# Top-k routing taken out of its own phase: half of the list found beside attention, half beside the first feed-forward pass

## The chip, the cores and the metric

The kernel runs on one core of one Trainium2 chip. The metric is the device time of one execution in microseconds; lower is better. Before the change it is 2995.66 us, the median of three runs (2990.07 to 3000.16).

## What is computed

One transformer block on x of 4096 tokens by 1024 channels, all in float32. The attention part has no sum over tokens: per token, 16 query heads meet 8 key and value heads through random sine and cosine features. Then a layer norm and a residual give x1. The second part routes: a router weight scores every token, and only the best half of the tokens goes through the feed-forward network.

```
x1  = x + layernorm(attention(layernorm(x)))
n   = layernorm(x1)
scores = n @ w_r + b_r                     # one number for each of 4096 tokens
idx = top_k(scores, 2048)                  # keep = 2048; ties go to the earlier token
y[idx] = gelu(n[idx] @ w1 + b1) @ w2 + b2  # 1024 -> 4096 -> 1024; other tokens get 0
out = x1 + layernorm(y)
```

## The kernel before

The program is three blocks one behind the other, with a barrier between: `attention_phase`, `route_phase`, `ffn_phase`. Inside a block every engine has a program of its own, written out by hand, and engines meet by semaphores alone; each engine takes its instructions strictly in order. Nearly every large product is done three times on halves (`split_passes`: hi x hi, hi x lo, lo x hi), so that float32 accuracy comes out of the faster matmul type.

**Attention.** After the projections, a loop over 32 tiles of 128 tokens, written out (t = 0 to 33), ends the block. TensorE in step t: `scores_of(t)`, `output(t-1, 0)` (24 products of 512 columns), `context_of(t)`, `output(t-1, 1)` (24 more). VectorE in step t: `mask(t)`, the output bias and statistics of tile t-1 (`add_bias`, L662 to L671), `context_low(t)`, `route(t-2)` (statistics of the finished x1 tile and its raw score, L681 to L685). GpSimd makes 1/sqrt of the variance (`scale_of`) and adds the residual; SyncE stores x1. After the last tile, the scores of all tokens are scaled at once: VectorE L716, GpSimd L548 and L550 (a power over 128x32), VectorE L718 to L722; SyncE stores scores and scales to DRAM. The next block starts when these stores and those of x1 have landed.

**Routing.** `route_phase` loads scores and three tables, turns scores into integers that sort alike, and finds the 2048th largest, 4 bits at a time in 8 rounds. A round is some small VectorE operations, a 128x512 compare (L1078), a 128x512 sum (L1080), and one TensorE product with a matrix of ones that adds over the 128 lanes (L1133). Ties are ranked by three products (L1138 to L1140), the chosen tokens are ranked likewise, and one-hot matrices (L1117, 4 pieces of 128x1024) and 32 products (L1144) write the list `chosen`. `chosen_at` is the place of the same token in the table of scales.

**Feed-forward.** Two passes over 1024 chosen tokens each (`hf` 0 and 1; 8 tiles of 128). A pass walks w1 and w2 in 16 chunks of 256 hidden units, each in 2 steps of 512 tokens: 32 steps a pass. TensorE in step s: `first` of step s+1 (48 products into `h_ps`), `second` of step s (48 products, in 8 groups j = 0 to 7, into 4 banks `o_ps`; group j waits for the add of group j-4). VectorE in step s: two weight pieces (`low_piece`, L1431), the low half of the activations (`low_h`, L1436), then 8 adds into the accumulator `acc` in SBUF (`add`, L1443). Each of the 4 pieces of a chunk goes through one single buffer `raw`: SyncE loads it (512 KB, L1310), ScalarE rounds it (L1537), VectorE takes the rest, and only then the next load goes out. `per_pass` runs the steps in a hardware loop of 4 steps an iteration, with the first and last pieces of a pass written out.

At the start of the first pass GpSimd gathers the 8 tiles of x1 into `acc` and their scales with indirect DMAs, then gathers the scales of the second pass's 8 tiles, then fills `acc` with the second bias (`set_acc`, L1357, twice 2048 KB, each once the four tiles that lay there are transposed), then gathers three x1 tiles of the second pass (`rows`) and residual rows (`res`).

Of the kernel before, what the change touches and what calls it, by code (L numbers as in the profile page):

```python
# [28 lines left out]

ROUND = 1.5 * 2.0 ** 23  # L30
# [4 lines left out]
def attention_phase(nc, x, w_qkv_t, b_qk, identity, head_sums, cos_t, sin_t, features, phase, v_bias, w_o_t, own_token, o_bias,  # L35
                    router, router_bias, h_scratch, norm_scratch, feat_scratch, v_scratch, out, score_out, scale_out):
# [33 lines left out]
    XR = 4  # L70
    BLOCK_DMAS = 1 + SUBS * KV_HEADS
    assert SUBS == HALVES == 2 and SUB * KV_HEADS == HEAD

    with ExitStack() as ctx:
# [60 lines left out]
        sb("past_spreads", [P, (1 + SPREADS) * TOK_BLOCK])  # L135
        scores = sb("scores", [P, tiles])
# [8 lines left out]
        att_ps = [[ps(f"att_ps{b}{r}", [P, 4 * P]) for r in range(2)] for b in range(2)]  # L145
# [60 lines left out]
        score_step = sem("m_score_step")  # L206
        score_stored = sem("m_score_stored")

        v_rows = v_scratch.rearrange("(b n c t) (g d) -> b c g t n d", n=GROUPS, c=SUBS, t=SUB, d=HEAD)
# [106 lines left out]
        def _(sp):  # L316
# [149 lines left out]
            for t in range(tiles + 2):  # L466
                if t == 0:
                    sp.wait_ge(mm_done, ALL)
                    sp.dma_start(bo[:], o_bias).then_inc(bo_in, 16)
                for g in tail_at(t):  # L470
                    slot(g)
                if t == 0:
                    load_router()
                    load_block(1)
                if t + 2 < tiles:
                    load_k(t + 2)
                if t >= 2:
                    store_x1(t - 2)
                if t % TILES == 0 and 0 < t < tiles - TILES:
                    load_block(t // TILES + 1)  # L480
                if 1 <= t <= XR:
                    load_x(t - 1)
                if 3 <= t and t - 3 + XR < tiles:
                    load_x(t - 3 + XR)
            sp.wait_ge(score_step, 5)
            sp.dma_start(score_out, scores[:]).then_inc(score_stored, 16)
            sp.dma_start(scale_out.rearrange("(p n) c -> p n c", p=P), scales[:]).then_inc(score_stored, 16)
            for t in range(tiles - XR, tiles):
                sp.wait_ge(x1_stored[t % XR], 16 * (t // XR + 1))
            sp.wait_ge(score_stored, 32)  # L490

        @block.gpsimd
        def _(pool):
# [28 lines left out]

            def residual(t):
# [15 lines left out]
            for t in range(tiles):  # L539
                if t == 0:  # L540
                    for g in tail_at(1):
                        slot(g)
                scale_of(t)
# [3 lines left out]
            pool.wait_ge(score_step, 1)  # L547
            nc.gpsimd.tensor_scalar(variances[:], moments2[:, :, 1], LN_EPS, None, ALU.add).then_inc(score_step, 1)  # L548
            pool.wait_ge(score_step, 2)
            nc.gpsimd.tensor_tensor(scales[:, :, 0], variances[:], neg_half.to_broadcast([P, tiles]), ALU.pow).then_inc(score_step, 1)  # L550

        @block.vector
        def _(dve):
# [82 lines left out]
            def mask(t):  # L636
# [3 lines left out]
                for r in range(2):  # L640
                    src = att_ps[t % 2][r][:].rearrange("p (nh t a) -> p nh t a", t=PAIRS, a=2)
# [31 lines left out]
            def route(t):  # L673
# [6 lines left out]
                for c in range(HALVES):  # L680
# [5 lines left out]
                                               op0=ALU.subtract, op1=ALU.mult, accum_out=scores[:, at:at + 1]).then_inc(scored, 1)  # L686
# [11 lines left out]
            for t in range(tiles + 2):  # L698
                if t < tiles:
                    mask(t)  # L700
                if t == 0:
# [3 lines left out]
                if t < tiles:  # L705
                    for c in range(SUBS):
                        context_low(t, c)
                if t >= 2:
                    route(t - 2)
                if 0 < t <= tiles:  # L710
                    add_bias(t - 1, 1)
                if t:
                    for g in tail_at(t):
                        slot(g)
            dve.wait_ge(scored, tiles)
            nc.vector.tensor_copy(variances[:], moments2[:, :, 1]).then_inc(score_step, 1)  # L716
            dve.wait_ge(score_step, 3)
            nc.vector.scalar_tensor_tensor(out=scales[:, :, 1], in0=moments2[:, :, 0], scalar=-1.0, in1=scales[:, :, 0],  # L718
                                           op0=ALU.mult, op1=ALU.mult)
            nc.vector.tensor_tensor(scores[:], scores[:], scales[:, :, 0], ALU.mult).then_inc(score_step, 1)  # L720
            dve.wait_ge(score_step, 4)
            nc.vector.tensor_scalar(scores[:], scores[:], br[:], None, ALU.add).then_inc(score_step, 1)  # L722
# [108 lines left out]
        def _(pe):  # L831
# [77 lines left out]
            def scores_of(t):  # L909

                bk, first = t // TILES, t % TILES * P
                if t == 1:
                    pe.wait_ge(roped, QK - 1)
                if t >= 2:
                    pe.wait_ge(masked, t - 1)
# [3 lines left out]
                for n in range(PER_TILE):  # L919
                    for c in range(SUBS):  # L920
                        m = SUBS * n + c
                        tok = slice(first + m * SUB, first + (m + 1) * SUB)
                        for r in range(2):
                            half = slice(r * HEAD, (r + 1) * HEAD)
                            last = nc.tensor.matmul(att_ps[t % 2][r][c * HEAD:(c + 1) * HEAD, n * HEAD:(n + 1) * HEAD],
# [38 lines left out]
            for t in range(tiles + 1):  # L964
                if t < tiles:
                    scores_of(t)
                if t == 0:
                    for g in tail_at(t):
                        slot(g)
                if t:  # L970
                    output(t - 1, 0)
                if t < tiles:
                    context_of(t)
                if t:
                    output(t - 1, 1)

def route_phase(nc, score_in, order_masks, token_ids, count_up, chosen, chosen_at, keep):

    lanes, per_lane = score_in.shape
    tokens = lanes * per_lane
    slots_a = keep // P
    SIGN = -2 ** 31
    DIGIT = 4
    VALUES = 2 ** DIGIT
    ROUNDS = 32 // DIGIT  # L990
    ABOVE = 2.0 * VALUES
    HOT_PIECES = 4
    PIECE = per_lane // HOT_PIECES

    with ExitStack() as ctx:
        sb = lambda n, s, d=F32: ctx.enter_context(nc.sbuf_tensor("r_" + n, s, d))
        ps = lambda n, s: ctx.enter_context(nc.psum_tensor("r_" + n, s, F32))
        sem = lambda n: ctx.enter_context(nc.semaphore("r_" + n))
        own = sb("own", [P, per_lane])
        masks = sb("masks", [P, 4, P])  # L1000
        ids = sb("ids", [P, per_lane])
        up = sb("up", [P, P])
        flip = sb("flip", [P, per_lane], I32)
        key = sb("key", [P, per_lane], I32)
        digit_i = sb("digit_i", [P, ROUNDS, per_lane], I32)
        digit = sb("digit", [P, ROUNDS, per_lane])
        alive = sb("alive", [P, per_lane])
        higher = sb("higher", [P, per_lane])
        rank = sb("rank", [P, per_lane])
        at_least = sb("at_least", [P, VALUES, per_lane])  # L1010
        lane_count = sb("lane_count", [P, VALUES])
        enough = sb("enough", [P, VALUES])
        best = sb("best", [P, 1])
        ones = sb("ones", [P, per_lane])
        over = sb("over", [P, per_lane])
        tie = sb("tie", [P, per_lane])
        incl = sb("incl", [P, per_lane])
        excl = sb("excl", [P, per_lane])
        total = sb("total", [P, per_lane])
        n_over = sb("n_over", [P, 1])  # L1020
        need = sb("need", [P, 1])
        sel = sb("sel", [P, per_lane])
        slot_i = sb("slot_i", [P, per_lane], I32)
        part_i = sb("part_i", [P, 2, per_lane], I32)
        part = sb("part", [P, 2, per_lane])
        picked = sb("picked", [P, per_lane])
        place = sb("place", [P, 2, slots_a], I32)
        hot_b = sb("hot_b", [P, per_lane, P], F32R)
        in_a = sb("in_a", [P, per_lane, slots_a])
        hot_a = sb("hot_a", [P, per_lane, slots_a], F32R)  # L1030
        rank_ps = ps("rank_ps", [P, per_lane])
        over_ps = ps("over_ps", [P, 1])
        count_ps = ps("count_ps", [P, VALUES])
        chosen_ps = ps("chosen_ps", [P, slots_a])

        loaded = sem("loaded")
        step = sem("step")
        counted = sem("counted")
        totalled = sem("totalled")
        rank_ready = sem("rank_ready")  # L1040
        ranked = sem("ranked")
        over_ready = sem("over_ready")
        over_summed = sem("over_summed")
        hot_ready = sem("hot_ready")
        listed = sem("listed")
        block = ctx.enter_context(nc.Block())

        @block.sync
        def _(sp):
            for dst, src in ((own, score_in), (masks, order_masks), (ids, token_ids), (up, count_up)):  # L1050
                sp.dma_start(dst[:], src).then_inc(loaded, 16)

        @block.vector
        def _(dve):
            done = [0]

            def link(instruction):

                done[0] += 1
                instruction.then_inc(step, 1)  # L1060
                dve.wait_ge(step, done[0])

            dve.wait_ge(loaded, 16 * 4)
            nc.vector.memset(ones[:], 1.0)
            nc.vector.memset(alive[:], 1.0)
            link(nc.vector.memset(higher[:], 0.0))

            link(nc.vector.tensor_scalar(flip[:], own[:].bitcast(I32), 31, SIGN, ALU.arith_shift_right, ALU.bitwise_or))
            link(nc.vector.tensor_tensor(key[:], own[:].bitcast(I32), flip[:], ALU.bitwise_xor))
# [700 lines left out]
```

## Time and profile before

| what | value |
|---|---|
| runs | 3000.16, 2990.07, 2995.66 us; median 2995.66 |
| profiled execution | 2997.84 us; its span from first to last instruction 2996.1 us |
| mean granted TensorE clock | 0.964 of full |
| TensorE products | 2802.2 us busy, 94% of the span |
| TensorE weight loads | 2196.8 us, 73% (they overlap the products) |
| VectorE | 1671.1 us, 56% |
| ScalarE | 811.4 us, 27% |
| GpSimd | 424.4 us, 14% |

In the rows, PE is TensorE, PEld its weight loads, DVE VectorE, ACT ScalarE, POOL GpSimd, SP SyncE, and a q behind a name is that engine's DMA issuing. Times are microseconds from the start of the span. Products are pipelined: one of 512 columns shows 0.39 us, while the next starts 0.23 us after it. L numbers are lines of the kernel before.

### The profile page before, as it was taken

The numbers are of one execution on the slowest core, as the hardware profiler recorded it, in microseconds if no ns is written. First come the engines' busy times: TensorE is split into PE (matmuls) and PEld (weight loads), VectorE is DVE, ScalarE is ACT, GpSimd is POOL, SyncE is SP. The second block draws the span as 40 slices with busy tenths as digits, with TensorE's granted clock in tenths as the row PEclk, the third lists the DMA queues.
The fourth block names the chain that finished last, engine by engine and source line by source line (L and its number), as shares of the span: only waits on it lengthen the run. The fifth ranks groups of instructions, "written<-read, shape, count | busy, mean of one in ns | idle before, by whom it ended". The sixth has DMA issues, their size and how long they took to land. (4 is left out here: it accounts for less than half of the span.)

```text
span 2996.1 us, 41492 instructions
## 1 busy us (share of the span) xinstructions
PE 2802.2 (94%) x15870; PEld 2196.8 (73%) x15870; DVE 1671.1 (56%) x2374; ACT 811.4 (27%) x1114; POOL 424.4 (14%) x452
## 2 busy tenths in 40 slices
PE   7999999999996999998289999999988999999995
PEld 6777776666664778886268888888866888888884
DVE  6887776777776566666434443444444344444434
ACT  3333334344343222221131212122232222212121
POOL 0222221111111222222220000000024000000003
PEclk9999999999997999999589999999998999999997
DMA  6566633445465766772141111111125111111112
GB/s 216 191 233 205 201 125 124 159 156 165 156 177 157 189 169 170 179 181 73 62 163 49 49 42 56 42 51 47 49 90 198 55 43 49 49 49 49 43 41 78
DMA packets 226985, 342.98 MB, mean 114 GB/s; under 512 B 52065, under 2 KB 118113, under 8 KB 226849
## 3 DMA queue, kind: packets, MB, share of 16 engines
q1 hardware_dynamic: 212128, 298.12, 33.3%
q0 software_dynamic: 9536, 33.58, 3.1%
q10 hardware_dynamic: 5184, 9.44, 1.0%
q8 instruction: 90, 1.47, 0.2%
q14 instruction: 47, 0.38, 0.0%
HBM read 248.34 MB, written 92.72 MB: 114 GB/s over the span
## 5 line engine op out<-in xcount | busy, mean ns | idle before, releaser
L1443 DVE TENSOR_TENSOR f_acc<-f_o_ps,f_acc 128x512 f32<-128x512 f32 x512 | 346.3, 688 | 243.7 <-PE f_o_ps L1665 243.7
L1647 PE MATMUL f_h_ps<-f_xt_hi,f_w_hi 128*128 128x512 f32 x1024 | 403.2, 394 | 13.7 <-DVE f_xt_lo L1450 13.7
L1665 PE MATMUL f_o_ps<-f_w_hi,f_h_hi 128*128 128x512 f32 x1024 | 401.6, 392 | 15.1 <-DVE f_acc L1443 15.1
L1647 PE MATMUL f_h_ps<-f_xt_lo,f_w_hi 128*128 128x512 f32 x1024 | 401.3, 392 | 0.0
L1647 PE MATMUL f_h_ps<-f_xt_hi,f_w_lo 128*128 128x512 f32 x1024 | 400.9, 392 | 0.0
L1665 PE MATMUL f_o_ps<-f_w_lo,f_h_hi 128*128 128x512 f32 x1024 | 400.7, 391 | 0.0
L1665 PE MATMUL f_o_ps<-f_w_hi,f_h_lo 128*128 128x512 f32 x1024 | 400.4, 391 | 0.0
L1537 ACT ACTIVATE f_w_hi<-f_raw 128x1024 fp32r<-128x1024 f32 x128 | 135.1, 1055 | 921.5 <-DMA f_raw<-in_w 921.4
L598 DVE SCALAR_TENSOR_TENSOR p_stacked<-p_mm,p_bias,p_cs 64x512 f32<-64x512 f32 x384 | 287.9, 750 | 137.5 <-ACT p_squares L752 84.9
L1431 DVE TENSOR_TENSOR f_w_lo<-f_raw,f_w_hi 128x1024 fp32r<-128x1024 f32 x128 | 156.3, 1221 | 340.3 <-ACT f_w_hi L1537 340.3
L509 POOL TENSOR_TENSOR p_stage<-p_stage,p_spread 128x512 f32<-128x512 f32 x128 | 168.8, 1324 | 525.2 <-DMA p_spread<-norm_scratch 511.3
L1665 PEld LDWEIGHTS f_o_ps<-f_w_hi,f_h_hi 128*128 128x128 f32 x1024 | 193.6, 189 | 56.6 <-DVE f_acc L1443 16.4
L1647 PEld LDWEIGHTS f_h_ps<-f_xt_hi,f_w_hi 128*128 128x128 f32 x1024 | 194.4, 190 | 55.5 <-issue 7.8
L1436 DVE TENSOR_TENSOR f_h_lo<-f_act_out,f_h_hi 128x512 fp32r<-128x512 f32 x128 | 92.4, 723 | 236.4 <-ACT f_h_hi L1549 235.4
L1647 PEld LDWEIGHTS f_h_ps<-f_xt_hi,f_w_lo 128*128 128x128 f32 x1024 | 194.0, 189 | 40.8
L1647 PEld LDWEIGHTS f_h_ps<-f_xt_lo,f_w_hi 128*128 128x128 f32 x1024 | 194.3, 190 | 40.0
L1665 PEld LDWEIGHTS f_o_ps<-f_w_hi,f_h_lo 128*128 128x128 f32 x1024 | 193.6, 189 | 40.5
L1665 PEld LDWEIGHTS f_o_ps<-f_w_lo,f_h_hi 128*128 128x128 f32 x1024 | 193.7, 189 | 40.2
L871 PE MATMUL p_mm<-p_h_hi,region_a_hi 128*128 128x512 f32 x512 | 219.4, 428 | 3.5 <-DVE region_a_lo L579 3.5
L871 PE MATMUL p_mm<-p_h_lo,region_a_hi 128*128 128x512 f32 x512 | 203.4, 397 | 0.0
L871 PE MATMUL p_mm<-p_h_hi,region_a_lo 128*128 128x512 f32 x512 | 203.2, 397 | 0.0
L1546 ACT ACTIVATE f_act_out<-f_h_ps,f_bias 128x512 f32<-128x512 f32 x128 | 87.0, 679 | 204.8 <-PE f_h_ps L1647 204.8
(180 smaller groups left out, 4331.0 us busy)
## 6 DMA issues: line engine op xcount, KB each, us to landing
f_raw<-in_w SPq DMA_DIRECT2D x128, 512.0 KB, 3.6
p_spread<-norm_scratch SPq DMA_DIRECT2D x256, 128.0 KB, 3.9
feat_scratch<-p_stage SPq DMA_DIRECT2D x128, 256.0 KB, 2.9
p_xt<-in_x SPq DMA_DIRECT2D x32, 512.0 KB, 4.1
m_kraw<-feat_scratch SPq DMA_DIRECT2D x32, 512.0 KB, 7.8
m_qf<-feat_scratch SPq DMA_DIRECT2D x8, 2048.0 KB
m_xr<-in_x SPq DMA_DIRECT2D x32, 512.0 KB, 7.2
out_x<-m_xr SPq DMA_DIRECT2D x32, 512.0 KB, 4.6
```

Source lines behind the costliest of these rows:

```text
L509: nc.gpsimd.tensor_tensor(stage[e % STAGES][:], stage[e % STAGES][:], spread[e % SPREADS][:], ALU.mult).then_inc(scaled, 1)
L598: last = nc.vector.scalar_tensor_tensor(out=stacked[n % STACKS][j][c * HEAD:(c + 1) * HEAD, :], in0=mm[g % MM_BANKS][rows, :], scalar=bias ...
L871: last = nc.tensor.matmul(bank[:], a, b, start=(k == 0 and t == 0), stop=(k == KT - 1 and t == 2))
L1431: nc.vector.tensor_tensor(lo, src, hi.bitcast(F32), ALU.subtract).then_inc(piece_l, 1)
L1436: nc.vector.tensor_tensor(h_lo[q % 2][:, f, :], act_out[f][:], h_hi[q % 2][:, f, :].bitcast(F32), ALU.subtract).then_inc(h_l, 1)
L1443: nc.vector.tensor_tensor(acc[at], o_ps[j % O_BANKS][:], acc[at], ALU.add).then_inc(added, 1)
L1537: nc.scalar.activation(hi, src, ACT.Copy).then_inc(piece_h, 1)
L1546: nc.scalar.activation(act_out[f][:], h_ps[q % 2][f][:], ACT.Gelu_apprx_tanh, bias=bias[:, bass.ds(c * FT + f, 1)]).then_inc(gelu_done, 1)
L1647: last = nc.tensor.matmul(h_ps[b][f][:], a, w, start=(k == 0 and t == 0), stop=(k == KT - 1 and t == 2))
L1665: last = nc.tensor.matmul(o_ps[j % O_BANKS][:], a, b, start=(f == 0 and t == 0), stop=(f == FT - 1 and t == 2))
```

## The change

`route_phase` is gone. A class `Router` holds its steps as methods, and it is used twice.

**The sure half.** Of the 24 tiles scored first (3072 tokens), the best 1024 are among the best 2048 of all, whatever the other 1024 tokens score. A first router finds these 1024 beside attention steps t = 25 to 31: keys at the end of step 25, two of the eight rounds in each of steps 26 to 29, ties and choice in 30, one-hot matrices and list in 31. Its columns are 24 instead of 32. Each tile's score is scaled in its own step (`score_scale` on GpSimd, `finish_score` on VectorE), and the block after the last tile is gone. The banks `att_ps` are no longer doubled; one of those freed serves the router. Scores stay in SBUF; only the scales go to DRAM.

**The rest.** The feed-forward block starts with the sure 1024 as its first pass. A second router, over all 4096 tokens with keep = 2048, takes the sure ones away (`without`) and lists the other 1024 beside steps 0 to 11 of the first pass: keys in step 0, one round in each of steps 1 to 8, ties in 9, choice in 10, list in 11. Its TensorE results go to bank `o_ps[3]`. The first 12 steps are therefore taken out of the loop and written out. GpSimd's order changes: the two fills of `acc` come right after the gathers of the first pass; the gathers for the second pass wait for the second list. SyncE loads the router's three tables ahead of the weights in this block, and once more in attention step 8.

A round computes a threshold, not digits: 15 trial values are compared, `candidates` before the count and `settle` after it.

```diff
+class Router:
+    DIGIT = 4
+    TRIALS = 2 ** DIGIT - 1
+    UPPER, LOWER = 24, 8
+    ROUNDS = (UPPER + LOWER) // DIGIT
...
+    def link(self, dve, instruction):
+        self.done += 1
+        instruction.then_inc(self.step, 1)
+        dve.wait_ge(self.step, self.done)
...
+    def candidates(self, dve, r):
...
+        if r == self.UPPER // self.DIGIT:
...
+        self.link(dve, v.tensor_scalar(self.trial[:], self.up[:, 1:1 + trials], self.weight(r), self.base[:], ALU.mult, ALU.add))
+        self.link(dve, v.tensor_tensor(self.at_least[:], value[:].unsqueeze(1).to_broadcast([P, trials, cols]),
+                                       self.trial[:].unsqueeze(2).to_broadcast([P, trials, cols]), ALU.is_ge))
+        v.tensor_reduce(self.lane_count[:], self.at_least[:], AX_X, ALU.add).then_inc(self.counted, 1)
+    def settle(self, dve, r, count_ps):
+        dve.wait_ge(self.totalled, self.past["totalled"] + r + 1)
+        v.tensor_scalar(self.enough[:], count_ps, float(self.keep), 0.0, ALU.is_ge, ALU.add,
+                        accum_out=self.best[:]).then_inc(self.sums_read, 1)
+        dve.wait_ge(self.sums_read, self.past["sums_read"] + r + 1)
+        self.link(dve, v.tensor_scalar(self.base[:], self.best[:], self.weight(r), self.base[:], ALU.mult, ALU.add))
+    def count(self, pe, r, count_ps):
+        pe.wait_ge(self.counted, self.past["counted"] + r + 1)
...
+        self.nc.tensor.matmul(count_ps, self.masks[:, 3, :], self.lane_count[:], start=True, stop=True).then_inc(self.totalled, 1)
+    def hot(self, dve, h):
...
+        if h:
+            dve.wait_ge(self.listed, self.past["listed"] + h)
...
+    def list_part(self, pe, h, chosen_ps):
+        pe.wait_ge(self.hot_ready, self.past["hot_ready"] + h + 1)
+        for n in range(self.part_cols):
...
 attention, VectorE, step t:
                 if t < tiles:
                     mask(t)
+                r = 2 * (t - FIRST_ROUND)
+                if 0 < r <= Router.ROUNDS:
+                    sure_route.settle(dve, r - 1, route_count)
+                if 0 <= r < Router.ROUNDS:
+                    sure_route.candidates(dve, r)
+                if t == TIES:
+                    sure_route.ties(dve)
+                if t == LISTING:
+                    sure_route.places(dve, route_rank)
+                    sure_route.hot(dve, 0)
...
                     for c in range(SUBS):
                         context_low(t, c)
+                if 0 <= r < Router.ROUNDS:
+                    sure_route.settle(dve, r, route_count)
+                    sure_route.candidates(dve, r + 1)
                 if t >= 2:
                     route(t - 2)
+                if t == TIES:
+                    sure_route.choose(dve, route_rank, route_over)
                 if 0 < t <= tiles:
                     add_bias(t - 1, 1)
+                if t >= 2:
+                    finish_score(t - 2)
+                if t == SURE_TILES + 1:
+                    dve.wait_ge(final, SURE_TILES)
+                    sure_route.keys(dve, scores[:, SURE_AT:tiles])
+                if t == LISTING:
+                    sure_route.write_list(dve, route_list, chosen[:, 0:sure // P], chosen_at[:, 0:sure // P], sure_listed,
+                                          GROUP // 2, tiles)
...
 attention, TensorE, step t:
                     output(t - 1, 0)
+                if 0 <= r < Router.ROUNDS:
+                    sure_route.count(pe, r, route_count)
+                if t == TIES:
+                    sure_route.rank_of(pe, 0, sure_route.tie, route_rank, route_over)
                 if t < tiles:
                     context_of(t)
                 if t:
                     output(t - 1, 1)
+                if 0 <= r < Router.ROUNDS:
+                    sure_route.count(pe, r + 1, route_count)
+                if t == TIES:
+                    sure_route.rank_of(pe, 1, sure_route.sel, route_rank, route_over)
+                if t == LISTING:
+                    sure_route.list_part(pe, 0, route_list)
...
 feed-forward:
+                for i in range(peeled):
+                    for q in range(2 * TB):
+                        step(hf, i, q)
-                with eng.Fori(0, chunks // 2 - 1) as i:
+                with eng.Fori(peeled, chunks // 2 - 1) as i:
...
+            route.load(sp, order_masks, token_ids, count_up, 0)
...
                 if new == 0:
-                    for e in range(TT, PASSES * TT):
-                        gather(x_scale[:, e, :], e, scales_in, x1_scale, chosen_at)
                     for tb in range(TB):
                         pool.wait_ge(turned, TILES * (tb + 1))
                         set_acc(tb)
+                    pool.wait_ge(rest_listed, 1)
+                    for e in range(TT, PASSES * TT):
+                        gather(x_scale[:, e, :], e, scales_in, x1_scale, chosen_at)
...
 feed-forward, VectorE, step s of the first pass:
+                if beside and 1 <= s <= Router.ROUNDS:
+                    route.candidates(dve, s - 1)
...
+                if beside and s == LISTING:
+                    for h in range(1, LIST_PARTS):
+                        route.hot(dve, h)
                 (low_piece, low_piece, low_h)
+                if beside and 1 <= s <= Router.ROUNDS:
+                    route.settle(dve, s - 1, route_count)
+                if beside and s == TIES:
+                    route.choose(dve, route_rank, route_over)
+                if beside and s == CHOICE:
+                    route.places(dve, route_rank)
+                    route.hot(dve, 0)
+                if beside and s == LISTING:
+                    route.write_list(dve, route_list, chosen[:, LISTED // P:], chosen_at[:, LISTED // P:], rest_listed, GROUP // 2, cols)
...
 feed-forward, TensorE: in first(), after product group number place = 0 to 15 of step s
+                if 1 <= s and place in (1, KT - 1):
+                    pe.wait_ge(added, O_BANKS + OPS * s)
+                if place == KT - 1 and 1 <= s <= Router.ROUNDS:
+                    route.count(pe, s - 1, route_count)
+                if s == LISTING and place % LIST_PARTS == 1:
+                    route.list_part(pe, place // LIST_PARTS, route_list)
...
 feed-forward, TensorE: in second(), ahead of group j = 3 of step s
+                if 1 <= s <= Router.ROUNDS:
+                    pe.wait_ge(route.sums_read, route.past["sums_read"] + s)
+                if s == LISTING:
+                    pe.wait_ge(route.list_read, route.past["list_read"] + 1)
```

## Rows read from the trace of the kernel before

**Rows 1.** Windows: busy time by engine, granted clock, DMA share, GB/s.

```profile
1347.61:1361.21 13.60, 13.60 (x177) 10.91 (x176) 8.84 (x14) 3.29 (x4) 3.46 (x4) 1.00 0.44 116
1420.00:1500.00 80.00, 23.00 (x94) 20.38 (x94) 39.43 (x123) 11.10 (x14) 20.11 (x17) 0.50 0.23 69
1620.40:1707.50 87.10, 87.10 (x386) 72.10 (x385) 36.37 (x48) 18.17 (x24) 0.00 (x0) 1.00 0.16 48
```

**Rows 2.** Timeline (start, duration): end of attention to the feed-forward's first DMA.

```profile
1422.60 0.08 DVE L685 DVE_READ_ACCUMULATOR m_y<-m_xr,m_moments,m_wr 128x1 f32 x1
...
1429.86 0.43 SPq L487 DMA_DIRECT2D scale_scratch<-m_scales  x1
1431.91 0.32 SPq L1051 DMA_DIRECT2D r_own<-score_scratch  x1
...
1480.82 0.33 SPq L1312 DMA_DIRECT2D f_ident<-in_identity  x1
```

**Rows 3.** Timeline: pieces of the routing phase, TensorE at half clock.

```profile
1440.85 0.19 DVE L1077 TENSOR_TENSOR r_rank<-r_rank,r_higher 128x32 f32<-128x32 f32 x1
1441.07 0.69 DVE L1078 TENSOR_TENSOR r_at_least<-r_rank,r_up 128x512 f32<-128x512 f32 x1
1441.80 0.69 DVE L1080 TENSOR_REDUCE r_lane_count<-r_at_least 128x16 f32<-128x512 f32 x1
...
1464.43 0.61 PE L1139 MATMUL r_rank_ps<-r_excl,r_masks 128*128 128x32 f32 x2
...
1464.86 0.61 PE L1140 MATMUL r_rank_ps<-r_tie,r_masks 128*128 128x32 f32 x2
...
1471.07 4.62 DVE L1117 TENSOR_TENSOR r_hot_b<-r_up,r_part 128x1024 fp32r<-128x1024 f32 x4
...
1472.34 7.00 PE L1144 MATMUL r_chosen_ps<-r_hot_a,r_hot_b 128*128 128x16 f32 x32 [3.76 <-DVE r_hot_b L1117]
```

**Rows 4.** Timeline: feed-forward opening, eight fp32 transposes between large products.

```profile
1509.32 1.03 PE L1628 MATMUL f_o_ps<-f_ident,f_acc 128*128 128x128 f32 x8
...
1510.11 0.47 PE L1647 MATMUL f_h_ps<-f_xt_hi,f_w_hi 128*128 128x512 f32 x1
```

**Rows 5.** Timeline: one attention step, brackets are the idle time before.

```profile
1349.30 1.96 DVE L644 TENSOR_TENSOR m_att<-m_att_ps,m_own 128x512 f32<-128x512 f32 x2
...
1354.42 1.16 PE L941 MATMUL m_ctx_ps<-m_att,m_vg 64*64 64x64 f32 x64
...
1354.53 0.69 DVE L662 TENSOR_TENSOR m_y<-m_y_ps,m_bo 128x512 f32<-128x512 f32 x1 [3.27 <-PE m_y_ps L957]
```

**Rows 6.** Timeline of VectorE: one feed-forward step.

```profile
1642.99 1.22 DVE L1431 TENSOR_TENSOR f_w_lo<-f_raw,f_w_hi 128x1024 fp32r<-128x1024 f32 x1
...
1654.84 0.69 DVE L1436 TENSOR_TENSOR f_h_lo<-f_act_out,f_h_hi 128x512 fp32r<-128x512 f32 x1 [3.52 <-ACT f_h_hi L1549]
1655.45 1.28 DVE L1443 TENSOR_TENSOR f_acc<-f_o_ps,f_acc 128x512 f32<-128x512 f32 x2
```

**Rows 7.** Timeline: step 0 of the first pass.

```profile
1512.50 0.84 POOL L1357 DMA_DIRECT2D f_acc<-in_b_rows  x1
...
1517.91 0.78 POOL L1357 DMA_DIRECT2D f_acc<-in_b_rows  x1 [4.57 <-PE f_o_ps L1628]
...
1536.16 1.06 ACT L1537 ACTIVATE f_w_hi<-f_raw 128x1024 fp32r<-128x1024 f32 x1 [8.84 <-DMA f_raw<-in_w]
...
1547.28 0.79 PE L1665 MATMUL f_o_ps<-f_w_hi,f_h_hi 128*128 128x512 f32 x1 [10.34 <-DVE f_acc L1443]
...
1552.42 0.39 PE L1665 MATMUL f_o_ps<-f_w_hi,f_h_hi 128*128 128x512 f32 x1
```

**Rows 8.** DMA issues, last number to landing: one load issued 1506.93, one 1515.04, one 1524.91.

```profile
f_raw<-in_w SPq DMA_DIRECT2D x1, 512.0 KB, 3.6
...
f_raw<-in_w SPq DMA_DIRECT2D x1, 512.0 KB, 7.2
...
f_raw<-in_w SPq DMA_DIRECT2D x1, 512.0 KB, 11.1
```

More of the change, by code:

```diff
@@ L70, in attention_phase @@
     XR = 4
+    sure = keep // 2
+    SURE_TILES = tiles - (keep - sure) // P
+    SURE_AT = (tiles - SURE_TILES)
+    FIRST_ROUND = SURE_TILES + 2
+    TIES, LISTING = FIRST_ROUND + 4, FIRST_ROUND + 5
     BLOCK_DMAS = 1 + SUBS * KV_HEADS
@@ L134, in attention_phase @@
         wr = sb("wr", [P, width])
-        sb("past_spreads", [P, (1 + SPREADS) * TOK_BLOCK])
-        scores = sb("scores", [P, tiles])
+        hot_b = sb("hot_b", [P, SURE_TILES, P], F32R)
+        raw_scores = sb("raw_scores", [P, tiles])
         scales = sb("scales", [P, tiles, 2])
@@ L546, in _ @@
                 residual(t)
[L547 to L550, printed above, removed]
+            score_scale(tiles - 1)
         @block.vector
@@ L714, in _ @@
                         slot(g)
[L715 to L722, printed above, removed]
         @block.scalar
@@ L1147, in ffn_phase @@
-def ffn_phase(nc, x1, x1_scale, w1, b1, w2, b2_rows, identity, chosen, chosen_at, out, keep):
+                if 0 <= r < Router.ROUNDS:
[4 more added lines that the diff above has]
+                    sure_route.list_part(pe, 0, route_list)
+        return sure_route.counts()
+def ffn_phase(nc, x1, x1_scale, w1, b1, w2, b2_rows, identity, order_masks, token_ids, count_up, scores, first_kept, chosen,
+              chosen_at, router_sems, router_past, out, keep):
@@ L1173, in ffn_phase @@
     LAG = 2
+    cols = scores.shape[1]
+    LISTED = keep // PASSES
+    LIST_PARTS = 4
+    TIES, CHOICE, LISTING = 1 + Router.ROUNDS, 2 + Router.ROUNDS, 3 + Router.ROUNDS
+    PEELED = LISTING // (2 * TB) + 1
     assert TB == 2 and OPS == 2 * TILES and TT == 2 * TILES
@@ L1190, in ffn_phase @@
         raw = sb("raw", [P, width])
+        with ExitStack() as over:
+            over_sb = lambda n, s, d=F32: over.enter_context(nc.sbuf_tensor("r_" + n, s, d))
+            hot_b = over_sb("hot_b", [P, cols // LIST_PARTS, P], F32R)
+            route = Router(nc, over_sb, router_sems, cols, keep, LISTED, LIST_PARTS, hot_b, router_past, first_kept)
         rows = [sb(f"rows{b}", [P, width]) for b in range(RING)]
@@ L1676, in step @@
             def step(hf, i, q):
-                first(hf, chunk_of(i, q + 1), (q + 1) % (2 * TB))
+                s = step_of(i, q)
+                first(hf, chunk_of(i, q + 1), (q + 1) % (2 * TB), s=s if hf == 0 and isinstance(s, int) and s <= LISTING else None)
                 second(hf, i, q)
```

384 lines of the change are left out of this document (210 added, 174 removed).

## The prediction

> **What bounds the kernel now.** I read the page, then windows over its stages. In an attention step TensorE is busy 13.60 of 13.60 us and VectorE 8.84; four feed-forward steps take 87.10, so a step takes 21.78 and one of its 96 products 0.227, while VectorE works 9.1 a step [rows 1]. TensorE sets the time in both stages, and what is added to it there counts in full; VectorE has 4.8 us a step to spare in attention and 12.7 in the feed-forward. In between, a stretch of 80 us has 23 us of TensorE work and a granted clock of 0.50, its lower level of 1.2 GHz [rows 1]. The timeline shows why: scores, stores, routing and loads stand one behind the other there [rows 2]. Last I went through the feed-forward's first steps, since the change reorders GpSimd's queue: TensorE stands 10.34 us in step 0 [rows 7].
>
> **What is removed.** The last tile's raw score is ready at 1422.68, and the feed-forward block's first DMA goes out at 1480.82 [rows 2]. What stays of this 58.1 us: two small VectorE operations, 0.22 each by the spacing of such operations [rows 3], and the store of the scales, from whose issue to the next block's first DMA it is 2.05 [rows 2]. GpSimd's two operations for the last tile run beside the product that makes its raw score. So the block begins at 1425.2, 55.6 earlier.
>
> **What attention pays.** TensorE: two fp32 products of the routing phase start 0.43 apart at the lower clock, and a list product takes 7.00/32 = 0.22 [rows 3]; at the full clock I take half, 0.215 and 0.11. Eight fp32 transposes between large products cost 0.79 in all, 0.10 each, switching included [rows 4], so this is the right size; I add 0.1 for each place where a group is put in. Eight counts cost 2.5, the seven ranking products at two places 1.7, 24 list products 2.7: 6.9. That is also the lower bound; at the lower clock's price it would be 12.
>
> Waits: a round at 24 columns is one small operation (0.22) and a compare and a sum over 360 elements instead of 512, about 0.56 each for 0.73 [rows 3]: 1.35. Settling the one before is 0.45. After the mask, which ends at 1351.26, VectorE has 3.2 us until TensorE comes to the context products at 1354.42 [rows 5], where the count now stands: 1.8 fits. Two rounds, two settles and the scaling of one score (0.45) make 4.05 in the 4.76 that a step has to spare. Behind a waiting count stand the context products, ScalarE's high part and VectorE's low part, which the next step's output needs. The seventh round has five more operations (1.1): I allow 0.3. In step 30 the choice (seven operations, 1.6) stands right ahead of ranking products that TensorE reaches at about the same time: between 0 and 1.6, I take 1.2. The one-hot matrix (3072 of the 4096 columns that took 4.62 [rows 3], so 3.5) delays `add_bias` in step 31 by about 1.3, and the output that needs the bank is a step away: nothing. Attention: 6.9 + 0.3 + 1.2 = 8.4.
>
> At nothing I put the per-tile scaling (cover: the spare 4.76; without it 32 x 0.45 = 14), the single `att_ps` (the context products ahead of the next scores already wait for the same mask), and SyncE's three loads in step 8 (0.43 each to issue [rows 2], ahead of x tiles that are asked for four tiles early; without that cover 1.4).
>
> **What the first pass pays.** TensorE: counts and ranks as before 4.2, 32 list products in four groups 3.9: 8.1, the lower bound. Waits, step by step from the first product: the adds of the step before end about 0.9 in, where the weight pieces now begin [rows 6], and TensorE asks for them after 6 products, at 1.4. The candidates (32 columns: 0.22 + 0.70 + 0.70 = 1.6; the seventh 2.8) are ready by 3.7, and the count stands after 24 products, at 5.4. Weight pieces and load start 1.6 later (2.8 in the seventh); the last low part waits 3.52 for ScalarE, and so for TensorE, anyway [rows 6], which covers it. Settling puts off the adds by 0.45; TensorE needs the first at 5.4 into `second`, and they now begin at about 2.2. Choice with the first one-hot piece puts 3.0 ahead of the adds: about 0.5 lost. In step 11 the one-hot buffer is written four times with TensorE's products between; the last comes after 30 products (6.8), three list groups (2.9) and a piece (1.2), 10.9 in. Only then come the weight pieces, the load behind them, ScalarE and the low parts, 12.46 from the first piece to the adds less the 3.52 of waiting [rows 6], some 9 to 9.7. The list is read 20.9 in; TensorE needs the bank at 14.7 + 18 x 0.227 = 18.8: a wait of 2.1. First pass: 8.1 + 0.5 + 2.1 = 10.7.
>
> **The opening.** Three loads go out ahead of the first weights (1.4 later, plus their bytes). ScalarE rounds that piece ahead of the first tile's normalisation, but then waits for gathers; I take 0.4 of a possible 2.5.
>
> **The fills.** In step 0 the adds stand behind two weight pieces, and the load of one, 3.6 us alone, took 7.2 beside the first fill and 11.1 beside the second fill and five gathers [rows 8]. It landed at 1536.1; 11.2 later TensorE went on, and twelve products took 5.14 instead of 2.72, at half clock [rows 7]. With the change the first fill no longer stands behind eight gathers and comes earlier, the five gathers are gone from here, and the second fill keeps its place. The load before is then nearly free (3.6 for 7.2), so this one goes out about 3 earlier, and takes 5 to 7 beside the second fill: it lands 7 to 9 earlier, and the wait falls to about 2.5. Gain 8; whether the clock still falls after so short a wait no row here tells, so half of 2.4: 9.2. Bounds: 0 (the second fill alone is enough to hold it) and 12.8 (no wait, no half clock).
>
> **Sum.** -55.6 + 8.4 + 10.7 + 0.4 - 9.2 = -45.3. The profiled execution took 2997.84, 2.2 over the median of the runs: 2952.5 against it, 2950.4 against the median. I say 2951.
>
> **Rivals.** (a) The fills bring nothing: the second fill and its 2048 KB still meet that load, or the first now meets an opening load. Then -36, 2960. For it speaks the 7.2 beside one fill alone. (b) VectorE comes late at the routing points. There are some 24 of them (8 counts, 2 rankings and a list in attention; the same with four list groups in the pass, less what I counted); every `link` is a wait of VectorE on itself, and if each point costs another microsecond, -21, 2975. Against it: the slacks above are 1 us or more at all but three. (c) More comes back: no step-0 wait at all, no waits at the points: -53, 2943.
>
> (d) Slower: each wait also trips the clock. After the wait in step 0 twelve products lost 2.4 [rows 7]. A point that waits 2 us and then runs so costs 4.4; 24 make 106, against 45 saved: 3056. It decides from ten such points on. Against it: `second` has a semaphore wait ahead of every group, and the granted clock is 1.00 over four steps [rows 1], since those are satisfied when TensorE comes. The Trainium skill, page "TensorE: Matmul & The Clock Gate", section "A second HAM failure mode: psum-queue depth-cycling", speaks for (d): small idle gaps between groups of matmuls that cycle through PSUM banks make the clock swing between its levels. This kernel has that shape, and the trace shows the swing after a long wait alone. (e) The block's start waits for something else that routing had hidden (a store of x1, code): no change, 2996. Stores of x1 go out before the score of their tile; I see nothing.
>
> **How the numbers follow.** Forecast (-38 to -52) 0.58; (a) 0.18; (b) 0.13; (c) 0.05; (d) 0.04; (e) 0.02. The likeliest gives 2951. 8 in 10 need the forecast, (a), (c) and the nearer half of (b): from 2942 (attention 6.9, pass 8.1, fills 12.8: -53.4) to 2971. Faster by more than 0.3%, 9 us and about what the runs' spread can tell: 0.94; within: 0.02; slower: 0.04.
>
> **What would show it.** Right: no idle stretch at half clock longer than some 30 us between attention and pass; the feed-forward's first DMA about 8 after 1425; attention steps 26 to 31 longer by 0.6 to 3; the steps of the first pass longer by 0.3, the list's by 6; step 0's wait for the adds 2 to 4. Wrong: counts that wait for VectorE in every step, products of 0.63 us beside them, or step 0 standing 10 us as before.

## The result, and the profile after

The changed kernel takes 2958.27 us, the median of four runs (2954.74 to 2963.09), beside 2994.07 for the kernel before on the same chip (2990.07 to 3000.16): a ratio of 0.988, with a 95% interval of 0.9856 to 0.9904. The forecast was 2951. By the medians the change brings 35.8 us where the sum said 45.3. The time lies in the range that was given (2942 to 2971); the gain lies below the 38 to 52 of the forecast itself.

The two profiled executions are 43.1 us apart (2997.84 and 2954.74), but not all of that is the change. The first tile's raw score begins at 998.46 before and at 987.71 after, ahead of any routing. Eight more profiled executions of variants of both kernels have it between 981.4 and 991.5, so it was this execution of before that ran late. Everything below is therefore told by stretches.

**The end of attention.** Timeline of the changed kernel, as [rows 2] show it for before:

```profile
1430.14 1.28 DVE L901 SCALAR_TENSOR_TENSOR m_y<-m_xr,m_moments,m_wr 128x1024 f32<-128x1024 f32 x1
1430.19 1.31 POOL L736 TENSOR_SCALAR m_variances<-m_moments 128x1 f32<-128x1 f32 x1 [1.65 <-DVE m_moments L899]
1431.35 0.08 DVE L901 DVE_READ_ACCUMULATOR m_y<-m_xr,m_moments,m_wr 128x1 f32 x1
1431.58 0.57 POOL L738 TENSOR_TENSOR m_scales<-m_variances,p_small 128x1 f32<-128x1 f32 x1
1432.18 0.21 DVE L908 TENSOR_SCALAR m_scales<-m_moments,m_scales 128x1 f32<-128x1 f32 x1 [0.76 <-POOL m_scales L738]
...
1432.61 0.34 SPq L697 DMA_DIRECT2D scale_scratch<-m_scales  x1
1434.56 0.35 SPq L1408 DMA_DIRECT2D f_ident<-in_identity  x1
```

From the end of the last raw score (1431.43) to the feed-forward's first DMA it is now 3.1 us, where [rows 2] have 58.1; the forecast was 2.5. The 0.6 more begins in the second line: GpSimd's addition of one number per lane lasts 1.31 us, as long as VectorE's product beside it, and VectorE then stands 0.76.

**The steps.** Windows over one attention step with two rounds in it, over the stretch of [rows 1] without work, and over one step of the first pass (columns as there):

```profile
1319.50:1335.10 15.60, 14.08 (x181) 11.54 (x181) 14.21 (x29) 3.28 (x4) 5.33 (x6) 1.00 0.60 146
1420.00:1500.00 80.00, 47.90 (x219) 39.24 (x219) 32.57 (x57) 32.96 (x42) 23.79 (x27) 0.79 0.51 170
1640.00:1662.01 22.01, 22.01 (x100) 18.24 (x99) 10.94 (x18) 4.94 (x7) 0.00 (x0) 1.00 0.16 48
```

The middle line holds 47.9 us of TensorE's work, for 23.0. The third is one step of the pass, full as in [rows 1], 0.23 longer than there. The first is the news: a step of 15.60 in place of 13.60 in which TensorE stands idle 1.5, while VectorE is busy 14.21 of it, by these rows. The rows of the counts (L141) show whom TensorE waited for. A group's line has the number of records, then the shortest, median and longest in ns; the last line has the idle time of TensorE ahead of them, and how often:

```profile
L141 PE MATMUL m_route_ps<-m_r_lane_count,m_r_masks x16: 177/262/283, 1319.4 to 1376.1; 128*128 128x15 f32 x16
L141 PE MATMUL f_o_ps<-r_lane_count,r_masks x16: 176/219/262, 1505.0 to 1659.0; 128*128 128x15 f32 x16
...
  DVE m_r_lane_count L126: 6.9, 4
```

Four waits of 6.9 us in all, every one at the first count of an attention step, and none at the counts of the pass. One of the four (timeline of three engines):

```profile
1347.14 0.23 DVE L123 TENSOR_SCALAR m_r_trial<-m_r_up,m_r_base 128x15 f32<-128x15 f32 x1
1347.32 2.40 POOL L743 TENSOR_TENSOR m_xr<-m_xr,m_y 128x1024 f32<-128x1024 f32 x1 [1.36 <-ACT m_y L1028]
1347.41 2.69 DVE L124 TENSOR_TENSOR m_r_at_least<-m_r_upper,m_r_trial 128x360 f32<-128x360 f32 x1
1350.14 0.53 DVE L126 TENSOR_REDUCE m_r_lane_count<-m_r_at_least 128x15 f32<-128x360 f32 x1
1350.72 0.40 PE L141 MATMUL m_route_ps<-m_r_lane_count,m_r_masks 128*128 128x15 f32 x2 [1.51 <-DVE m_r_lane_count L126]
...
1354.84 0.53 DVE L124 TENSOR_TENSOR m_r_at_least<-m_r_upper,m_r_trial 128x360 f32<-128x360 f32 x1
```

The same compare takes 2.69 here and 0.53 in the second round of the step. It began 0.09 after GpSimd's residual add and ended 0.38 after it (1350.10 for 1349.72). In the step before, it is the compare again (2.71); in the first of the four it is the trial (L123, 1.94), in the seventh round the first of its extra operations (L116, 2.40), and these two ended within 0.04 of the add. VectorE's busy time in such a row is waiting. Two more operations of the changed kernel were drawn out in the same place: the ties in step 30 (L153, 2.46) and one of the list's operations in step 31 (L185, 2.32). Behind the first, TensorE's ranking products waited 0.35; behind the second, nothing.

**The fills** (timeline of the first pass, as [rows 7]):

```profile
1455.62 0.84 POOL L1454 DMA_DIRECT2D f_acc<-in_b_rows  x1
1471.85 0.78 POOL L1454 DMA_DIRECT2D f_acc<-in_b_rows  x1 [15.39 <-PE f_o_ps L1745]
...
1493.92 0.50 PE L1806 MATMUL f_o_ps<-f_w_hi,f_h_hi 128*128 128x512 f32 x1 [3.26 <-DVE f_acc L1541]
1494.26 0.39 PE L1806 MATMUL f_o_ps<-f_w_lo,f_h_hi 128*128 128x512 f32 x1
1494.49 0.40 PE L1806 MATMUL f_o_ps<-f_w_hi,f_h_lo 128*128 128x512 f32 x1
```

The fills go out 16.2 us apart instead of 5.4, TensorE's wait in step 0 is 3.26 instead of 10.34, and the products behind it start 0.23 apart: no half clock (at half clock they start 0.43 apart).

### The profile page after: what moved, and what is told of

Same layout as the page of the kernel before. It is cut to its first block and busy times, and to the rows that moved or that the text cites. A ratio compares the mean times of both kernels' runs of the same rounds, so it can differ in the third digit from the quotient of the medians.

```text
span 2953.0 us, 41470 instructions
## 1 busy us (share of the span) xinstructions
PE 2794.6 (95%) x15924; PEld 2190.6 (74%) x15924; DVE 1708.4 (58%) x2510; ACT 811.4 (27%) x1114; POOL 480.2 (16%) x514
```

## The experiments

The theory (A) was that VectorE's small operations and GpSimd's 2.4 us add shut each other out; the rival (B), that a round is simply too long for its place. The attention's cost below is the time from the start of tile 23's raw score to that of tile 31's, less 103.15 us before: 17.9 for the changed kernel.

**Order.** The rounds ahead of the mask:

```
+ r = 2 * (t - FIRST_ROUND)
+ if 0 < r <= Router.ROUNDS: sure_route.settle(dve, r - 1, route_count)
+ if 0 <= r < Router.ROUNDS: sure_route.candidates(dve, r)
+ if t == TIES: sure_route.ties(dve)
  if t < tiles: mask(t)
- (the same four lines)
```

> The changed kernel with one thing moved: in the attention steps VectorE settles the round before and scores the first round of the step ahead of the mask, no longer behind it. Theory A (VectorE's small operations on one SBUF operand and GpSimd's 2.4 us residual add shut each other out; behind the mask they meet, ahead of it they don't): the trial operation takes 0.23 us in place of 1.94, TensorE's waits at the first count of a step fall from 6.9 us in all to under 0.5, the eight products at half clock behind the 2.58 us wait are gone (1.6): some 8 us less than the changed kernel, about 2950. Theory B (VectorE is late because the round itself is too long for its place; the order of the work beside it doesn't matter): waits within 1 us of 6.9, and the mask, now later, makes TensorE wait for it: 2958 or more.

2948.70 us (2945.95 to 2955.40, four runs), ratio 0.9877 (0.9847 to 0.9906). The ratio alone can't tell it from the changed kernel's 0.988, which was taken on another chip; the three runs below, on the chip of this one, took 2955.80 to 2957.21. No count waits. The trial and the compare (groups, ns), and, by the timeline, the mask, which now lies beside the add:

```profile
L123 DVE TENSOR_SCALAR m_r_trial<-m_r_up,m_r_base x8: 233/234/234, 1317.5 to 1366.8; 128x15 f32<-128x15 f32 x8
L124 DVE TENSOR_TENSOR m_r_at_least<-m_r_upper,m_r_trial x6: 533/534/534, 1317.8 to 1352.8; 128x360 f32<-128x360 f32 x6
```

```profile
1346.33 2.05 DVE L860 TENSOR_TENSOR m_att<-m_att_ps,m_own 128x512 f32<-128x512 f32 x2
1347.35 2.40 POOL L743 TENSOR_TENSOR m_xr<-m_xr,m_y 128x1024 f32<-128x1024 f32 x1 [1.36 <-ACT m_y L1028]
```

The mask reads one operand from PSUM and takes 2.05 beside the add, as it does alone (1.96 in [rows 5]). Attention costs 6.4 instead of 17.9. That is more than the 6.9 of waits: both stretches at half clock are gone too, and the ties take 0.23. Against B it speaks that the operations take their usual time again; but here the rounds also begin earlier, and the next two runs, which leave them in their place, tell more.

**Split.** GpSimd's add in four pieces of 256 columns:

```
- nc.gpsimd.tensor_tensor(xr[t % XR][:], xr[t % XR][:], y[t % 2][:], ALU.add).then_inc(x1_done, 1)
+ for c in range(4):
+     at = slice(c * width // 4, (c + 1) * width // 4)
+     last = nc.gpsimd.tensor_tensor(xr[t % XR][:, at], xr[t % XR][:, at], y[t % 2][:, at], ALU.add)
+ last.then_inc(x1_done, 1)
```

> The changed kernel with GpSimd's residual add cut into four pieces of 256 columns (about 0.65 us each), nothing else. Theory A (the two shut each other out for the length of one instruction): the operation behind the mask waits for one piece at most, so no more than 0.9 us in place of 1.94 to 2.40; the waits at the first counts fall from 6.9 to under 2; some 5 to 7 us less than the changed kernel. Theory B: operations and waits as they were, 2958.

2955.80 us (2949.69 to 2965.35), ratio 0.9904 (0.9872 to 0.9936). By the time it can't be told from the changed kernel, by the trace it can: three of the four waits are gone, the one of the seventh round stays (2.43), and attention costs 14.5. With the rounds in the same place as in the changed kernel, B doesn't explain that. Timeline of the seventh round:

```profile
1356.38 2.81 POOL L745 TENSOR_TENSOR m_xr<-m_xr,m_y 128x256 f32<-128x256 f32 x4 [1.36 <-ACT m_y L1031]
1356.39 0.77 DVE L116 TENSOR_SCALAR m_r_above<-m_r_upper,m_r_base 128x24 f32<-128x24 f32 x1
1357.08 0.78 DVE L117 TENSOR_SCALAR m_r_value<-m_r_upper,m_r_base 128x24 f32<-128x24 f32 x1
1357.89 0.66 DVE L118 SCALAR_TENSOR_TENSOR m_r_value<-m_r_lower,m_r_value 128x24 f32<-128x24 f32 x1
1358.59 0.64 DVE L121 TENSOR_TENSOR m_r_value<-m_r_value,m_r_above 128x24 f32<-128x24 f32 x1
```

Four pieces, and four VectorE operations of 24 columns that each last as long as a piece (0.18 to 0.24 alone). They take turns instruction by instruction, so a chain of four short operations behind four pieces is as late as one behind the whole add. The waits came to 2.5; the expected "under 2" was for chains of one.

**Form.** The numbers 1 to 15 in a PSUM bank, so that the trial has no SBUF tensor to read:

```
+ sure_route.up_ps = past_mm[:, 0:Router.TRIALS]     # copied from up once, at the first round
- tensor_scalar(self.trial[:], self.up[:, 1:1 + trials], self.weight(r), self.base[:], ...)
+ tensor_scalar(self.trial[:], self.up_ps, self.weight(r), self.base[:], ...)
```

> The changed kernel with the numbers 1 to 15 copied into an unused PSUM bank once, in attention alone, so that the trial operation reads PSUM in place of SBUF; the operations ahead of it in the seventh round still read SBUF. Theory A1 (only operations with one tensor operand that read and write SBUF are shut out): the trial takes about 0.25 beside GpSimd's add, the compare behind it 0.53 as before, three of the four waits at first counts (4.3 us of 6.9) are gone, the one of the seventh round (2.58) stays. Theory A2 (every operation of VectorE that reads two SBUF tensors is shut out too, as the Trainium skill, page 'SBUF — State Buffer', has it): the compare, with two SBUF tensors, takes the stall over (1.5 to 2 us in place of 0.53), and the waits stay at 6.9. Theory B: nothing changes.

2957.21 us (2948.46 to 2960.38), ratio 0.9892 (0.9859 to 0.9925); waits 6.1, attention 18.6. The trial is free of the add now (0.23 in all eight rounds), and the compare has taken its place (timeline, then the groups):

```profile
1349.11 2.40 POOL L748 TENSOR_TENSOR m_xr<-m_xr,m_y 128x1024 f32<-128x1024 f32 x1 [1.36 <-ACT m_y L1033]
1349.19 2.71 DVE L128 TENSOR_TENSOR m_r_at_least<-m_r_upper,m_r_trial 128x360 f32<-128x360 f32 x1
```

```profile
L127 DVE TENSOR_SCALAR m_r_trial<-m_past_mm,m_r_base x8: 232/232/233, 1318.6 to 1374.2; 128x15 f32<-128x15 f32 x8
L128 DVE TENSOR_TENSOR m_r_at_least<-m_r_upper,m_r_trial x6: 533/1148/2717, 1318.8 to 1356.6; 128x360 f32<-128x360 f32 x6
```

So A2: the trial from SBUF to SBUF is shut out, the compare of two SBUF tensors as well, the trial that reads PSUM is not. Not everything from SBUF to SBUF is shut out, though. The sum over the trials (L126) is not; in the split run (timeline) it takes its usual 0.53 in the middle of the pieces of the add:

```profile
1342.39 2.42 POOL L745 TENSOR_TENSOR m_xr<-m_xr,m_y 128x256 f32<-128x256 f32 x3 [1.36 <-ACT m_y L1031]
1343.56 0.53 DVE L126 TENSOR_REDUCE m_r_lane_count<-m_r_at_least 128x15 f32<-128x360 f32 x1
```

The Trainium skill, page "SBUF — State Buffer", section "Who interferes with whom", has this rule: VectorE and GpSimd share a pair of ports that is locked for a whole instruction; an operation of VectorE needs it in its two-port mode or when it reads two SBUF tensors. The runs agree, in both directions: 2.40 and 2.71 for 0.23 and 0.53 on VectorE, and on GpSimd 1.31 (L736, in all 32 tiles) for the 0.22 of an operation of the same kind and size (L725).

**List.** The 24 list products of attention in three groups of eight:

```
- sure_route.list_part(pe, 0, route_list)                    # 24 behind output(30, 1)
+ list_some(pe, 0): behind k = 4 of output(30, 1); 1 and 2: behind k = 1 and k = 5 of output(31, 0)
+ write_list one step later
```

> The changed kernel with the 24 list products of attention put in as three groups of eight among the output products, 12 to 15 large products apart, and the list read one step later. Theory C (24 small products in a row, 2.74 us, are what lowers TensorE's clock for the next eight products): no products 0.43 apart behind them, 1.6 us less, 0.2 more for two more places; 1.4 less than the changed kernel. Rival D (the clock falls for another reason at that time): some eight products stay 0.43 apart, the time is the same or 0.3 longer.

2955.88 us (2954.36 to 2962.99), ratio 0.99 (0.987 to 0.993); attention costs 17.2, with half clock behind an earlier wait (1.53) in place of that behind the list. In the changed kernel (timeline), eight products behind the list start 0.43 apart, at the lower clock:

```profile
1406.39 2.74 PE L203 MATMUL m_route_ps<-m_r_hot_a,m_hot_b 128*128 128x8 f32 x24
...
1410.28 0.63 PE L1196 MATMUL m_y_ps<-region_a_hi,m_ctx_lo 128*128 128x512 f32 x1
1410.70 0.63 PE L1196 MATMUL m_y_ps<-region_a_hi,m_ctx_hi 128*128 128x512 f32 x1
...
1413.65 0.40 PE L1196 MATMUL m_y_ps<-region_a_lo,m_ctx_hi 128*128 128x512 f32 x1
```

With groups of eight there are none. But neither are there any in the kernel of the order experiment, which keeps the 24 in one piece (2.74 at 1399.55, the next fifteen products 0.23 apart). So the list in one piece was followed by the lower clock in four of five profiled executions, and those four had also stood 1.95 to 2.58 us in the seventh round; the list in groups was not, though TensorE stood 2.60 there. C as put falls, and what more it takes stays open.

**Fills alone.** The kernel before, with GpSimd's queue changed as the change leaves it; and a second kernel without the added wait:

```
+ for tb in range(TB):
+     pool.wait_ge(turned, TILES * (tb + 1))
+     set_acc(tb)
+ pool.wait_ge(added, O_BANKS + OPS * 11)      # not in the second kernel
  for e in range(TT, PASSES * TT):
      gather(x_scale[:, e, :], e, scales_in, x1_scale, chosen_at)
- (the three lines of the fills)
```

> The kernel before, with GpSimd's queue alone changed as the change leaves it: the two fills of the accumulator ahead of the eight gathers of scales, and these and the five gathers behind them held back until step 11. The prediction's step: TensorE's 10.34 us wait in step 0 falls to about 3 (3.26 in the changed kernel), the twelve products at half clock behind it are gone, 9 us less than before, ratio 0.997. Rival (a): the second fill alone holds the load as long: the wait stays above 8 and the time as it was.

> The kernel before with the two fills ahead of the eight gathers of scales, but the gathers right behind them as before. If the early first fill brings the gain, the wait in step 0 is again about 3 us. If the gathers beside the second fill are what held the load (the prediction counts both), the wait is between 5 and 10, and the time within 0.2% of before.

2979.53 us (2973.60 to 2986.54, ten runs), ratio 0.997 (0.9956 to 0.9985); and 2983.05 (2972.86 to 2990.30, ten), ratio 0.9979 (0.9964 to 0.9995). TensorE's wait in step 0 is 4.12 in the first, and in the second:

```profile
1522.86 0.50 PE L1665 MATMUL f_o_ps<-f_w_hi,f_h_hi 128*128 128x512 f32 x1 [2.84 <-DVE f_acc L1443]
1523.20 0.39 PE L1665 MATMUL f_o_ps<-f_w_lo,f_h_hi 128*128 128x512 f32 x1
1523.43 0.49 PE L1665 MATMUL f_o_ps<-f_w_hi,f_h_lo 128*128 128x512 f32 x1
1523.71 0.63 PE L1665 MATMUL f_o_ps<-f_w_hi,f_h_hi 128*128 128x512 f32 x1
```

From the feed-forward's first DMA to the first products of the pass boundary it is 729.47 and 728.23, for 738.21 before: 8.7 and 10.0 less. With the fills first, holding the gathers back as well brings nothing that these runs can tell. But it does not follow that the gathers cost nothing before. There the five gathers of x1 and residual rows went out right behind the second fill. Timeline of the last of them, and issues with the time to landing (the fill is the one of 1517.91 in [rows 7]):

```profile
1524.11 1.38 POOL L1340 DMA_INDIRECT f_res<-out_x,chosen  x1 [0.30 <-issue]
```

```profile
f_acc<-in_b_rows POOLq DMA_DIRECT2D x1, 2048.0 KB, 9.3
f_res<-out_x,chosen POOLq DMA_INDIRECT x1, 11.7
```

The fill landed at 1527.2 and this gather at 1535.8; the load of 11.1 in [rows 8] landed at 1536.0, so it came in with the last gather and not with the fill. In the second kernel the fills are 14.3 us apart and the five gathers begin 11.9 behind the second fill. There the four loads from 1490.88 on took 7.2, 3.6, 4.3 and 3.7, and the next, beside the gathers, 5.7, too late for the wait in step 0. What held the load before was two fills and five gathers close together; how much of it was either's, no run here tells apart. The half clock, expected to go in the first, stayed: in both some eight products run slow behind the wait.

**Together.** Order, list in groups, and SyncE's three routing loads of the pass behind the first four weight loads; and the changed kernel once more.

> The changed kernel with three things: the rounds ahead of the mask (as in the earlier run with that order), the attention list in three groups of eight, and SyncE's three routing loads of the pass behind the first four weight loads. Expected against the changed kernel: 11.5 us less in the attention steps (measured there with the order alone), 1 less behind the list where the clock fell there, and 0.5 less in the opening if the three loads are what lengthened it (0 if it was ScalarE's order): some 12 less, 2946 or so, ratio to before 0.984. If the loads now meet the load that step 0 needs, its wait of 3.26 us grows to 5 or more.

> The changed kernel as it is, once more, beside the others: the time within 0.3% of 2958, the attention waits within 1 us of 6.9 and the step-0 wait within 1 us of 3.26, since the order of the work sets them; the eight products at half clock behind the 24 list products may or may not come again (of the four runs with the list in one piece three had them).

2945.34 us (2942.12 to 2951.09, five runs), ratio to before 0.985 (0.9829 to 0.9872), the lowest here, though its interval meets that of the order alone; the changed kernel beside it 2959.18 (2947.86 to 2962.97, six), 0.9899 (0.988 to 0.9917). Attention costs 6.4, no more than the order alone, so the groups add nothing there. The opening (first DMA to first product of 512 columns) takes 21.08; in the six profiled executions with the three loads in front it is 22.02 to 25.18, in the three of before's order 20.87 to 21.43: the loads do lengthen it, by about 1 (one execution against six). Step 0 waits 2.27. The changed kernel repeats its attention steps to 0.02 us (17.9 again; the list was followed by the lower clock again); step 0 waited 1.86, which is more than the expected 1 us from 3.26.

## Why the prediction was right, and where it was off

The mechanism was right: the phase is gone, TensorE pays for what goes beside it, the fills give back. Term by term, forecast and measured:

- **Removed:** -55.6; 58.1 less 3.1 is -55.0.
- **Opening and fills:** 0.4 and -9.2; 0.6 and -9.5 (the wait shorter by 7.1, and the 2.4 of half clock, which did not come back, where half was allowed). Alone, the new order gave -8.7. The reasoning had counted the second fill and the five gathers together; the load did land with the last gather, and the share of each is not shown.
- **First pass:** 10.7. From the first product to the boundary it is 717.44 for 716.78, with 9.5 of fills taken off: 10.2. Choice and list waited 0.61 and 1.58 (0.5 and 2.1); eight steps with one count each are 0.245 longer (0.315); the list's four groups take 0.81 each to the next large product, 3.2 in all (3.9).
- **Attention:** 8.4; 17.9. This is the term that was mis-sized. The waits at the rankings in step 30 are 0.96 (1.2): 0.61 for the choice and 0.35 for the drawn-out ties, which were at nothing. The waits at the counts are 6.9 (0.3). Behind the list and behind the seventh round's 2.58 us wait, some eight products each ran at half clock: 10 starts in 3.88 and 3.89 us, where 2.28 is usual, 3.2 together, which was nowhere in the sum. The rest is 6.8. It looks like the 6.9 put for TensorE's work, but is not that alone: the order experiment has the same products, and its 6.4 less its two waits (0.61, and 0.28 ahead of the context products) leaves 5.5. The other 1.3 lies mostly with the waits. By TensorE's starts, a step with two counts takes 13.86 there and 15.64 in the changed kernel with a wait of 1.52, so 0.26 more than the wait itself: a row counts idle time from the end of a product's 0.39, though the next would have started after 0.23.

-55.0 + 17.9 + 0.6 + 0.7 = -35.8 (the 0.7 is the pass with the fills in it), which is what the medians say. The profiled executions add 9.1 by which the one of before was late at tile 23, and 1.9 that the second pass took longer after, for a reason that stays open: -43.0 of their 43.1.

The step that failed is "After the mask, which ends at 1351.26, VectorE has 3.2 us ... 1.8 fits". The 1.8 was priced from the routing phase [rows 3], where GpSimd does nothing, and the gap was read from VectorE's row alone. In [rows 5] VectorE stands idle 3.27 ahead of its add; it is the place where GpSimd's add lies, whose row the prediction did not look up (timeline of the kernel before):

```profile
1352.07 2.41 POOL L526 TENSOR_TENSOR m_xr<-m_xr,m_y 128x1024 f32<-128x1024 f32 x1 [1.36 <-ACT m_y L787]
```

So the cover that was counted on, an idle VectorE, was there in the row and not to be had by these operations: waits of 6.9 where 0.3 was allowed. The order experiment, with the rounds moved away from the add, costs 6.4, so there the forecast of 8.4 would have been too high: a step with two counts is 0.25 longer, 0.13 a count, where 0.31 was put. Of the signs of being wrong that it named, some came: the first count waited in all four attention steps with rounds, and products of 0.63 us came behind one of these waits. No count of the pass waited, and step 0 did not stand 10 us.

**The rivals.** The time is 2 us from rival (a), 2960, but its mechanism did not happen: the fills brought 9.5. What came was (b), VectorE late, at four points out of the 24, by 1.3 to 2.6 each. A time that fits a rival does not show it. (d) was right in kind and small: three waits of 1.3 to 1.5 in the changed kernel were not followed by the lower clock, the one of 2.58 was, as was the list, 3.2 us in all and not 106. What the Trainium skill, page "TensorE: Matmul & The Clock Gate", section "A second HAM failure mode: psum-queue depth-cycling", describes does not show in the two steps whose windows are above: their granted clock is 1.00, with a routing group in each. The forecast had 0.94 on faster.

## What to carry to other kernels

Before work is put into an engine's idle gap, look at what the other engines do in that gap: a short VectorE operation of 0.2 to 0.5 us (here a scaling or a choice from SBUF to SBUF, or a compare of two SBUF tensors) can take as long as the 2.4 us GpSimd add that it meets. Such work is cheapest moved to another place in the step (here ahead of the mask, 11.5 us less in the attention stretch); beside the add, the sum over the trials and a trial that reads PSUM kept their time. Compare stretches that begin at the same event, since the profiled executions of these kernels lie up to 17 us apart (981.4 to 998.5) ahead of any routing.

## What the runs showed that was not expected

The length of a wait does not alone tell whether TensorE's clock falls to its lower level. In step 0 the changed kernel waited 3.26 and 1.86 with the next products at the full clock, while 2.84 in the kernel before with the fills moved was followed by half clock, and in attention a wait of 1.51 to 1.53 was followed by it twice (once each in the list and form runs) and five times not. GpSimd's addition of one number per lane is drawn out like VectorE's operations: 1.31 for 0.22.
